# Spread matmuls over all 128 rows, fewer of them per step, selections in the second weights' buffer, value bias folded into the output bias

## The edit

The selections (SEL) take all 128 rows: a spread's matmul reads all rows of PA instead of 32, with zeros for the other pairs. They no longer have a buffer of their own but lie in the first 3072 columns of W2S; GpSimd makes them at the start and again in the preparation of the linear attention, and the second weights are loaded in each FFN block once its last spread is drained. Ahead of step 0 one duo is sent per step instead of one and a half, from step 0 on one in every two steps; so 8 of 30 duos (causal) and 20 of 27 (FFN) are sent ahead of step 0. The bias of the values is no longer added by a matmul of one row for every tile of values: its product with the output weights is added to the output bias once per FFN block.

```diff
-        share = (3 * (st - begin + 1) + 1) // 2 if st < 0 else sent + 1
-        while sent < min(share, len(duos)):
+        while sent < min(st - begin + 1 if st < 0 else -begin + st // 2 + 1, len(duos)):
...
-    SEL = sb("SEL", 2 * 3 * 2 * P, BF16)
-    I32S = sb("I32S", 32)
+    SEL = W2S[:, 0:3 * PAIRS * P].bitcast(BF16)
...
+    def sp_second_weights(sp):
+        for e in range(EXPERTS):
+            sp.dma_start(w2v[:, e, :, :], w2[e, :, :].rearrange("(c p) d -> p c d", p=P)).then_inc(s_w2, 16)
+        sp.dma_start(w2v[:, EXPERTS, :, :], rw2.rearrange("(c p) d -> p c d", p=P)).then_inc(s_w2, 16)
...
-    def pool_selections(pool):
-        pool.tensor_tensor(I32S[:, :], IDF[:, 0:32], IDF[:, 32:64], ALU.add).then_inc(s_sel, 1)
...
+    def pool_selections(pool, done):
+        pool.memset(SEL, 0.0).then_inc(s_sel, 1)
+        pool.wait_ge(s_sel, done + 1)
+        sel = SEL.rearrange("p (w k j e c) -> p w k j e c", w=2, k=3, j=PAIRS, e=2)
+        one = IDF[:, :].rearrange("p (j e d) -> p j e d", j=PAIRS, e=2)
...
+        def pe_value_bias(pe):
+            pe.wait_ge(s["bv"], 1)
+            pe.matmul(bank(7)[:, 0:P], BVB, W[:, 3 * D:4 * D], start=True, stop=True).then_inc(s["bvo"], 1)
+
+        def dve_value_bias(dve):
+            dve.wait_ge(s["bvo"], 1)
+            dve.tensor_tensor(BO, bank(7)[:, 0:P], FBO[:, :], ALU.add).then_inc(s["bo"], 1)
...
-                if not causal:
-                    pe.matmul(dst, ONES[0:1, :], FBV[:, :], start=True, stop=False)
-                ins = pe.matmul(dst, XT[c][:, P * i:P * i + P], W[:, 2 * D:3 * D], start=causal, stop=True)
+                ins = pe.matmul(dst, XT[c][:, P * i:P * i + P], W[:, 2 * D:3 * D], start=True, stop=True)
...
-                    r = slice(32 * (pair // 2), 32 * (pair // 2) + 32)
-                    ins = pe.matmul(SB[place[j] % 3], sel_[r, w, k, pair % 2, :], PA[w][k][r, chunk(c)], start=k == 0, stop=k == 2)
+                    ins = pe.matmul(SB[place[j] % 3], sel_[:, w, k, pair, :], PA[w][k][:, chunk(c)], start=k == 0, stop=k == 2)
...
+                    if not causal and i == QUADS - 1:
+                        sp.wait_ge(s["drained"], place[duos[-1][1]] + 1)
+                        sp_second_weights(sp)
```

More of the change, by code:

```diff
@@ L148, in build @@
     LB = sb("LB", 4 * D)
-    FBV = sb("FBV", D, F32, 1)
+    FBV = sb("FBV", 1)
     FBO = sb("FBO", D)
@@ L192, in build @@
     ZERO = QT[:, :].bitcast(F32)[:, 0:SLOT_TILES * D]
-    n_first, n_rest = 4 + 2, 4 + 2 + 4 + 4 + 3 + 2 + NE
+    n_first, n_rest = 4 + 2, 4 + 2 + 4 + 4 + 3 + 2
     n_cst = 6
-    n_sel = 1 + 3 + 12
+    n_sel = 1 + 12
+    s_w2 = sem("w2_loaded")
     w2v = W2S[:, :].rearrange("p (e c d) -> p e c d", c=FC, d=D)
@@ L214, in sp_inputs @@
         loads += [(LB[:, 0:3 * D], l_bqkv.partition_broadcast(P)), (LB[:, 3 * D:4 * D], l_bo.partition_broadcast(P))]
-        loads += [(FBV[:, :], f_bqkv[2 * D:3 * D].rearrange("(o d) -> o d", o=1)), (FBO[:, :], f_bo.partition_broadcast(P)),
+        loads += [(FBV[:, :], f_bqkv[2 * D:3 * D].rearrange("(p o) -> p o", o=1)), (FBO[:, :], f_bo.partition_broadcast(P)),
                   (FBQ[:, 0:1], f_bqkv[D:2 * D].rearrange("(p o) -> p o", o=1)),
@@ L221, in sp_inputs @@
         loads += [(B2S[0:EXPERTS, :], b2), (B2S[EXPERTS:NE, :], rb2.rearrange("(o d) -> o d", o=1))]
-        loads += [(w2v[:, e, :, :], w2[e, :, :].rearrange("(c p) d -> p c d", p=P)) for e in range(EXPERTS)]
-        loads += [(w2v[:, EXPERTS, :, :], rw2.rearrange("(c p) d -> p c d", p=P))]
         assert len(loads) == n_rest
@@ L231, in pool_constants @@
         pool.memset(MQK, 0.0).then_inc(s_cst, 1)
-        pool.memset(SEL[:, :], 0.0).then_inc(s_sel, 1)
         pool.wait_ge(s_cst, 3)
@@ L320, in _ @@
                 norm_pool(pool, s, 1)
+                pool_selections(pool, n_sel)
                 pool.wait_ge(s["xh"], TILES)
@@ L405, in _, with attention @@
                     act.activation(R1[c % 2], QK[c % 2], ACT.Relu).then_inc(s["relu"], 1)
-    def attention(causal):
+    def attention(causal, tag=None):
         s = phase_sems("attention", ("st", "mv", "ve", "rstd", "xh", "turned", "xt", "qk", "a0", "r1", "a1", "a2k", "a2q", "vp", "vt", "u",
-                                     "filled", "drained", "score", "max", "part", "minus", "rows", "pv", "kept", "rcp", "done", "masked"))
+                                     "filled", "drained", "score", "max", "part", "minus", "rows", "pv", "kept", "rcp", "done", "masked", "bv", "bvo", "bo"))
         keys, groups, start, steps, units, early, duos, sched = attention_schedule(causal)
@@ L429, in attention @@
         mx_ = MX[:, :].rearrange("p (r t h c) -> p r t h c", t=CT, h=QUAD, c=PARTS)
-        sel_ = SEL[:, :].rearrange("p (w k r c) -> p w k r c", w=2, k=3, r=2)
+        sel_ = SEL.rearrange("p (w k j c) -> p w k j c", w=2, k=3, j=PAIRS)
         var = MV[:, :].rearrange("p (t two) -> p t two", two=2)[:, :, 1]
@@ L461, in lowest, with pool_value_bias @@
             return max(0, kt - CT * groups[i][0]) * P if causal else 0
+        BVB, BO = arena(18432, P), arena(18560, P)
+        def pool_value_bias(pool):
+            pool.tensor_copy(BVB, FBV[:, 0:1].to_broadcast([P, P])).then_inc(s["bv"], 1)
+        def pe_value_bias(pe):
[4 more added lines that the diff above has]
+            dve.tensor_tensor(BO, bank(7)[:, 0:P], FBO[:, :], ALU.add).then_inc(s["bo"], 1)
         def dve_stats(dve, c):
@@ L600, in pool_residual @@
             u = U[:, :].rearrange("p (t d) -> p t d", d=D)
-            pool.tensor_tensor(u, u, FBO[:, :].unsqueeze(1).to_broadcast([P, TILES, D]), ALU.add).then_inc(s["u"], 1)
+            pool.wait_ge(s["bo"], 1)
+            pool.tensor_tensor(u, u, BO.unsqueeze(1).to_broadcast([P, TILES, D]), ALU.add).then_inc(s["u"], 1)
         def bank_free(pe, n):
@@ L785, in _ @@
                     pool_constants(pool)
+                else:
+                    pool_value_bias(pool)
                 for c in range(CHUNKS):
@@ L788, in _ @@
                     if causal and c == 1:
-                        pool_selections(pool)
+                        pool_selections(pool, 0)
                 for c in range(CHUNKS):
@@ L816, in _ @@
                 dve_stats(dve, 1)
+                if not causal:
+                    dve_value_bias(dve)
                 dve_normalise(dve, 0)
@@ L886, in _ @@
                     pe.transpose(bank(5)[:, 0:n], B1R[0:n, :], IDF[0:n, 0:n]).then_inc(s_wt, 1)
+                if not causal:
+                    pe_value_bias(pe)
                 pe_turn(pe, 0)
@@ L890, in _ @@
                     pe.wait_ge(s_wtc, 2)
+                else:
+                    pe.wait_ge(s["bo"], 1)
                 pe_project(pe, 0)
@@ L894, in _ @@
                 pe_turn(pe, 3)
-                if causal:
-                    pe.wait_ge(s_sel, n_sel)
+                pe.wait_ge(s_sel, n_sel * (1 if causal or tag == "first" else 2))
                 for c in range(CHUNKS):
@@ L1165, in _ @@
                 dve.wait_ge(s["w"], 32)
+                dve.wait_ge(s_w2, 16 * NE * (1 if tag == "first" else 2))
                 dve.wait_ge(s["slot"], 2)
@@ L1252, in _ @@
                 pe.wait_ge(s["w"], 32)
+                pe.wait_ge(s_w2, 16 * NE * (1 if tag == "first" else 2))
                 def first(c):
@@ L1412, in ffn @@
     def ffn(tag):
-        attention(False)
+        attention(False, tag)
         project_out(FW[:, 3 * D:4 * D], U, U)
```

## The computation

```python
def ffn(x):                                   # 16 heads of 8, 8 experts of 512
    qkv = ln(x, g1, b1) @ Wqkv + bqkv
    ctx = softmax(q @ k.T / sqrt(8)) @ v      # all 2048 keys, no mask
    x = x + ctx @ Wo + bo
    t = ln(x, g2, b2)
    moe = W2[e] @ gelu(W1[e] @ t + b1[e]) + b2[e]    # e: the token's best expert
    rm = gelu(t @ rW1 + rb1) @ rW2 + rb2             # every token
    return x + moe * gate * c0 + rm * c1
x = x + causal_attention(ln(x))
x = x + ffn(ln(x))
x = x + linear_attention(ln(x))
x = x + ffn(ln(x))
```

## The kernel as it stood

| what | value |
|---|---|
| median of the timed runs | 2451.19 us |
| profiled execution: its own time, its span | 2454.75 us, 2452.7 us |
| TensorE busy | 2202.7 us, 90% of the span |
| VectorE busy | 1813.5 us, 74% |
| ScalarE busy | 1716.1 us, 70% |
| spreads, L574, TensorE | 576 matmuls, 147.4 us busy |
| row of the value bias, L516, TensorE | 64 matmuls, median 394 ns |
| second weights, W2S, loaded once | eight transfers of 256 KB and the residual expert's |

### Its profile

One profiled execution on the slowest core, in us unless ns is written; L12 is line 12 of the kernel. 1 busy time (PEld: TensorE's weight loads), 2 busy tenths in 40 slices (PEclk: granted clock), 3 DMA queues, 4 the chain that ended last, 5 costly groups with the idle time before them and its releaser, 6 DMA issues. The chain is left out here.

```text
span 2452.7 us, 38178 instructions
## 1 busy us (share of the span) xinstructions
PE 2202.7 (90%) x14283; PEld 732.3 (30%) x14283; DVE 1813.5 (74%) x2235; ACT 1716.1 (70%) x3432; POOL 303.9 (12%) x559
## 2 busy tenths in 40 slices
PE   7898899979999999999976958899999999999677
PEld 3232222233122222222225844412222222222366
DVE  5568889424899999999905359369999999995233
ACT  4677778744588888888872523357888888888433
POOL 3111110013000000000004054130000000000122
PEclk7899999875699999999997979658999999999789
DMA  3000000000000000000002100000000000000111
GB/s 103 2 2 2 1 2 2 1 0 1 1 1 1 1 1 2 1 1 1 2 1 70 41 15 1 1 1 1 1 2 1 1 1 2 1 1 1 39 51 53
DMA packets 34308, 25.38 MB, mean 10 GB/s; under 512 B 4718, under 2 KB 30812, under 8 KB 34140
## 3 DMA queue, kind: packets, MB, share of 16 engines
q1 hardware_dynamic: 32092, 18.92, 2.6%
q0 software_dynamic: 2048, 4.20, 0.6%
HBM read 14.52 MB, written 7.86 MB: 9 GB/s over the span
## 5 line engine op out<-in xcount | busy, mean ns | idle before, releaser
L700 DVE TENSOR_REDUCE MX<-PS 128x2 f32<-128x1024 f32 (+2 forms) x1344 | 1529.8, 1182 | 182.1 <-PE PS L628 131.4
L755 ACT ACTIVATE AR<-PS 128x512 f32<-128x512 f32 (+2 forms) x2688 | 1349.8, 588 | 207.9 <-PE PS L648 207.2
L628 PE MATMUL PS<-KT,QT 64*128 64x512 bf16 (+3 forms) x2688 | 860.8, 396 | 25.1 <-DVE MX L700 22.3
L648 PE MATMUL PS<-QT,KT 64*128 64x512 bf16 (+2 forms) x2688 | 812.8, 380 | 71.7 <-ACT AR L755 34.8
L661 PE MATMUL PS<-AR,V 128*9 128x512 f32 (+3 forms) x5376 | 692.0, 587 | 0.8 <-POOL AR L731 0.6
L648 PEld LDWEIGHTS PS<-QT,KT 64*128 64x128 bf16 x2688 | 204.8, 94 | 851.8 <-ACT AR L755 698.6
L628 PEld LDWEIGHTS PS<-KT,QT 64*128 64x128 bf16 x2688 | 190.2, 94 | 277.7 <-DVE MX L700 266.6
L574 PE MATMUL PS<-AR,SEL 32*128 32x512 bf16 x576 | 147.4, 579 | 9.1 <-ACT KT L587 5.9
L738 DVE RECIPROCAL RC<-AR 128x16 f32<-128x16 f32 x48 | 11.8, 245 | 154.6 <-ACT AR L768 154.6
L661 PEld LDWEIGHTS PS<-AR,V 128*9 128x9 f32 x5376 | 79.9, 88 | 154.5 <-issue 132.2
L719 POOL CAST MP<-NM 128x16 bf16<-128x16 f32 x48 | 9.5, 198 | 854.1 <-DVE NM L707 854.1
(11 more groups left out here) (191 smaller groups left out, 1483.1 us busy)
## 6 DMA issues: line engine op xcount, KB each, us to landing
QT<-in_L_ffn_W_dram SPq DMA_DIRECT2D x2, 2048.0 KB, 8.2
AR<-slot_in_dram SPq DMA_DIRECT2D x12, 256.0 KB, 4.4
slot_out_dram<-AR SPq DMA_DIRECT2D x48, 64.0 KB, 1.5
W2S<-in_L_ffn_W_dram SPq DMA_DIRECT2D x8, 256.0 KB
slot_in_dram<-QT SPq DMA_DIRECT2D x1, 1536.0 KB, 7.5
QT<-AR SPq DMA_DIRECT2D x96, 6.0 KB
X<-in_L_attn_a_x_dram SPq DMA_DIRECT2D x4, 256.0 KB, 4.0
out_dram<-X SPq DMA_DIRECT2D x1, 1024.0 KB, 5.1
```

The source lines that it names most:

```text
L628: ins = pe.matmul(dst, q, k, start=True, stop=not diagonal)
L648: pe.matmul(dst[:, lo:CHUNK], k, q, start=True, stop=True).then_inc(s["filled"], 1)
L700: dve.tensor_reduce(mx_[:, i % 2, tt, 2 * pair:2 * pair + 2, part], src, AX.X, ALU.max).then_inc(s["max"], 1)
L755: act.activation(dst, SB[n % 3][:, lo:CHUNK], ACT.Exp, scale=SCALE).then_inc(s["drained"], 1)
```

## Expected

TensorE at clock 0.50 was taken to limit the 20 steps before step 0. Net some 8 us per FFN block, twice, plus about 10 (bias) and perhaps 4 (causal): 30 us less, slightly discounted, to 2425 us, range 2395 to 2460.

## Measured

New time over old: 0.9762, so faster.

The changed kernel takes 2393.45 us (median of four, 2391.56 to 2394.89) against 2451.61 us for the kernel before: a ratio of 0.9762 (95% interval 0.9745 to 0.9779), 58 us less.

A forecast was written before the change was run, and what follows sets the result against it.

The forecast's parts named there:

- the bias matmuls: FFN blocks: the 64 matmuls adding the bias of the values, two overlapping, take about 10 us with them when removed.
- The clock in the 20 steps: Steps before step 0, FFN block: wide spreads lift the clock from 0.50 for most of the stage; 17 us less per block.
- "about 50": Length in us of an FFN block's 20 steps before step 0: VectorE's 40 units, 47 us, with gaps.
- The late duos: FFN block from step 0 on: seven duos moved there cost 1.37 us each, up to 10 us per block.
- the clock staying at 0.50: FFN steps before step 0: 20 duos each 1.3 us longer, late ones add 10 us; some 2470 us; slower given 0.17.
- The causal attention: Causal attention: 8 instead of 12 duos sent ahead, each of the 22 others costing more; perhaps 4 us saved.
- the making of the selections off the path: Making the selections, like reloading the weights, was to stay off the path; no time was charged for it.

## Afterwards

### Why the prediction missed its range

It forecast 2425 us (2395 to 2460), 26 us less than before; the measured 2393.45 us is 58 us less. The direction was right, and so was the rise of the clock in the steps before step 0; one term of the sum was far too small.

**Main cause, and the step that failed: the bias matmuls were priced by their own length.** The prediction took some 10 us off for the 64 matmuls that add the bias of the values, because they vanish. They were worth some 36 us. In the kernel before, with these matmuls given 128 rows in place of one and nothing else changed, the ratio was 0.9852 (0.0148 x 2452 us), with every one of them still in place; with the bias moved away it was 0.9852 as well. In the changed kernel, the matmuls put back with 128 rows cost nothing (2393.37 us), put back with one row 19 us (2412.10 us). So it is the single row that costs, and the rows show two ways, neither of them in the sum:

- The clock. With 128 rows in place of one, the projections' stage of the kernel before, from an FFN block's first projection to its first unit, fell from 49.3 us at a granted clock of 0.57 to 32.0 us at 0.82. In the changed kernel, with the wide early spreads, it is 27.1 us at 0.87 and 27.2 us at 0.86.
- Slower starts. Even at a granted clock of 1.00, one-row matmuls and the 128-row value matmuls between them start 0.42 us apart, against 0.22 us when all have 128 rows. Over the 32 starts of a block, 16 bias and 16 value matmuls of two records each in the trace, that is some 6 us (an estimate); the rest of the 17 us is put down to the clock, and no run separates the two.

The prediction asked which matmuls hold the clock down in the 20 steps before step 0, and did not ask it in the stage just before, though its clock could have been read off the same trace. Even by its own row the term was small: 64 matmuls of 394 ns, two at a time, are 12.6 us.

**The clock in the 20 steps: it rose as forecast, but gave less of the shortening than it was credited with.** It rose from 0.50 to 1.00, VectorE became the limit (46.1 of 47.4 us busy), and the steps fell from 66.7 to 47.4 us, against "about 50". With 32-row spreads in the changed kernel TensorE was busy 49.97 of 51.35 us at 0.52 in one block and 47.61 of 50.41 us at 0.59 in the other, which shows the width as the cause of the clock. Yet the steps were then only 3 to 4 us longer. With the bias moved away in the kernel before, narrow spreads and the old schedule (one and a half duos, pairs of spreads, per step), they took 65.3 and 65.9 us; with wide spreads and the old schedule 58.0 us. So sending 20 duos ahead in place of 27 shortened them more than the clock did, by 14 to 16 us with narrow spreads and about 10.6 us with wide ones. The Trainium skill, in "TensorE: Matmul & The Clock Gate", section "What's actually happening", says that the gate is set by how busy TensorE has been recently. If busy means the busy time of the trace, these runs disagree: the stretch that was busy 49.97 of 51.35 us had the lower clock, the one busy 43.85 of 47.4 us the upper.

**The late duos: right.** The seven duos moved behind step 0 were to cost up to 10 us per block; from step 0 on it was 9.4 and 9.6 us (628.2 and 628.0 to 637.6).

**What width and schedule are worth: not additive.** With the bias moved, the ratios are 0.9852 (narrow, old schedule), 0.9801 (narrow, new schedule), 0.9766 (wide, old schedule) and 0.9762 (both). Against the first, which still has the old selections and loads the second weights once, wide spreads alone give about 21 us and both together about 22; the new schedule gives about 12 us to narrow spreads and nothing measurable to wide ones. The prediction charged the late duos to the wide spreads as a price; they are the schedule's, and only balance what it saves earlier.

**A sum that does not come out.** For the clock staying at 0.50, the prediction had 25 us lost and a time of 2470 us; 25 us on 2451 are 2476 us. No run had wide spreads at that clock.

**The causal attention: 4 us saved were forecast, about 1.5 us came.** Its last score came at 509.6 us in place of 511.1, and kernels with the same causal attention differ there by 3 us (511.1 to 514.1 with the old one), so the gain is not clear of that spread. Its steps before step 0 fell from 28.4 to 18.6 us, but what follows took 6 us more, and the first projection came at 18.3 us in place of 14.6. The prediction had put the making of the selections off the path, and this is where it was not. VectorE, kernel before, then GpSimd and VectorE, kernel after (timeline, then these four by their line: count, shortest, median and longest in ns, first and last start):

```profile
12.47 1.12 DVE L488 TENSOR_SCALAR XH<-X,MV,RSTD 128x128 f32<-128x128 f32 x4
```

```profile
11.46 5.21 POOL L243 MEMSET W2S<- 128x6144 bf16 x1
...
12.48 4.89 DVE L502 TENSOR_SCALAR XH<-X,MV,RSTD 128x128 f32<-128x128 f32 x4
...
L502 DVE TENSOR_SCALAR XH<-X,MV,RSTD x2: 4106/4188/4270, 12.5 to 12.7; 128x128 f32<-128x128 f32 x2
L502 DVE TENSOR_SCALAR XH<-X,MV,RSTD x2: 337/354/372, 16.7 to 17.0; 128x128 f32<-128x128 f32 x2
```

The four normalisations take 4.89 us beside GpSimd's clearing of the selections, 1.12 us without it; the two that started under it took 4.27 and 4.11 us, until it ended at 16.67 us, and the two behind them 0.37 and 0.34 us. The three kernels without the new selections start the first projection at 14.6 us, the five with them at 18.3. That the clearing is the cause was read from these rows and not tried by itself; nor was the reload of the second weights, whose transfers run beside the steps from step 0 on. The second making of the selections, in the linear attention, shows no such price: from the first FFN block's last score to the second's first projection the kernels with it took 268 to 274 us, those without it 270 to 271.

### What to carry to other kernels

Read the granted clock stage by stage, and where it is low while TensorE is busy, look for matmuls that use few of the array's rows: widening them, even with zeros, can cost nothing and give back time to all their neighbours. A small matmul is not to be priced by its own length alone: ask what it does to the clock of its stage and to the matmuls between which it stands, and try it at 128 rows, which separates its rows from its presence. Narrow matmuls laid side by side gain nothing if they halve the clock: here a duo took 1.46 us packed at 0.50 and 1.47 us unpacked at 1.00.

### What the runs showed of the hardware that was not expected

- How long TensorE is busy did not tell its clock: 97% busy with 32-row spreads (49.97 of 51.35 us) stood at 0.52, 92% busy with 128-row ones (43.85 of 47.4 us) at 1.00. In the projections' stage, about 120 matmuls each way, bias matmuls of one row went with 0.57 and of 128 rows with 0.82 in the otherwise unchanged kernel.
- Fp32 matmuls of one row made the stream slower at the same clock: at 1.00, matmuls of one row and of 128 rows in turn started 0.42 us apart, matmuls that all had 128 rows 0.22 us apart. Why is open.
- With the one-row matmuls in the changed kernel, the projections' stages of the two FFN blocks, alike in their instructions, took 33.8 us at a mean clock of 0.89 and 39.0 us at 0.74 in one execution: the clock did not follow the same course twice.
- Beside a GpSimd clearing of 5.21 us four VectorE operations took 4.89 us in place of 1.12, while the statistics just before, which overlap it as well, were not slowed (0.86 us in both kernels). The Trainium skill, "GPSIMD Engine Reference", section "1. Specifications", says that GpSimd shares its SBUF interfaces with VectorE and that VectorE instructions in some modes, or with two SBUF inputs, contend with it; the rows fit that, but do not show in which mode the four ran.
